# Another order of the items of an attention step, and scores five pairs ahead instead of three

### What is the reference?

```python
# L1_attn: linear position bias, causal
scores = jnp.einsum('bhqd,bhkd->bhqk', Q, K) / math.sqrt(hd)
scores = scores + alibi[None]
scores = jnp.where(causal[None, None], scores, -jnp.inf)
attn = jax.nn.softmax(scores, axis=-1)
out = jnp.einsum('bhqk,bhkd->bqhd', attn, V).reshape(B, S, D)
...
# L1_ffn, first part: rotary positions, 16 query heads over 4 key heads, causal
scores = jnp.einsum('bqhd,bkhd->bhqk', q, k) * scale
scores = jnp.where(causal[None, None], scores, jnp.finfo(scores.dtype).min)
probs = jax.nn.softmax(scores, axis=-1)
attn = jnp.einsum('bhqk,bkhd->bqhd', probs, v)
...
# then a mixture of 8 experts, two for each token
```

### Which lines change?

The string of 208 items is replaced by another with the same number of each item, and SLEAD becomes 5. Nothing else is edited. Two more score pairs are done ahead of the first step, and correspondingly fewer in the last; where the code counts from SLEAD (loads of the next operands and stores of empty rows on GpSimd), the counts move with it. In the old string the row turns stand at places 97, 122, 171 and 206 (from 0) and the output turns at 33, 75, 205 and 207; in the new one the row turns are at 90, 119, 154 and 206 and the output turns at 91, 121, 153 and 207.

```diff
-SLEAD = 3
+SLEAD = 5
...
 ORDER = (
-    "smsvsmssmsmvssmvvmsmsvmsmvsmmssvstsmvssmmvssmvsmsmvsmmvmssvmsmssmvmssmvsmsmtssvmsmvsmsmv"
-    "smsmsmvmmrmsmsvsmsvmssmsvmmsmvsmmvrsmvmsmvmsmsmsmvsmsmvsmsvmmsmvsmsmmsvmsmvsmsmsvmsrmvsm"
-    "smsmvmsmvssmvmsmsmvssmssmvvmstrt"
+    "smvsmsssmvmsmsvmsmvmsmvsmsmsmvmsmvssmsmvsmsvsmsmsvmsmvsmmvmssvmsmvssmvmsmsvsmsmvmsmmsmvs"
+    "mmrtsmsvsmmvsmsvmmsvssmsmsmvsmmrvtsmsvmmsmvsmssmvmsmsvsmmsmsmvmsstrmsmvsmsvmsmvsmvmssvms"
+    "ssmvmsmsmvmsmvmssvmssmsmsvvmssrt"
 )
```

### What does the profiler show before the change?

The page is one execution under the profiler, slowest core; times in us unless marked ns, Lnnn a source line. Parts: engine busy times, 40 slices in busy tenths (PEclk is TensorE's granted clock), DMA queues, the critical chain, the costliest instruction groups (busy, mean ns, idle before and its releaser), DMA issues. The chain is left out here.

```text
span 2821.0 us, 52669 instructions
## 1 busy us (share of the span) xinstructions
PE 2436.4 (86%) x17986; PEld 1230.1 (44%) x17987; DVE 1910.1 (68%) x4088; ACT 1509.8 (54%) x3293; POOL 469.5 (17%) x693
## 2 busy tenths in 40 slices
PE   3219995599999999999999999999998683999997
PEld 1115552244444444444444444444443562666664
DVE  4576763778888888888888988888893462222221
ACT  2103331077777777777777777777778341222221
POOL 0000000011111111111111111111000164222222
PEclk7559997599999999999999999999999896999999
DMA  1215667943344344323223213223110882333333
GB/s 55 103 37 161 205 193 175 91 75 73 64 72 82 64 70 80 67 55 62 48 47 62 56 38 66 52 46 62 32 36 23 264 290 68 67 67 67 67 67 64
DMA packets 167183, 238.07 MB, mean 84 GB/s; under 512 B 51872, under 2 KB 126768, under 8 KB 160928
## 3 DMA queue, kind: packets, MB, share of 16 engines
q0 software_dynamic: 36720, 105.84, 19.8%
q1 hardware_dynamic: 130256, 129.44, 17.5%
HBM read 111.80 MB, written 122.36 MB: 83 GB/s over the span
## 5 line engine op out<-in xcount | busy, mean ns | idle before, releaser
L1349 DVE TENSOR_REDUCE a_mx<-banks 128x1 f32<-128x512 f32 (+3 forms) x2560 | 1379.0, 603 | 229.0 <-PE banks L1156 109.6
L1305 ACT ACTIVATE a_p<-banks 128x512 f32<-128x512 f32 (+3 forms) x2560 | 1170.8, 544 | 362.0 <-PE banks L1171 234.8
L1156 PE MATMUL banks<-a_k,a_q 48*128 48x512 f32 (+7 forms) x2560 | 572.6, 448 | 87.2 <-DMA a_k<-aug_rows 49.1
L1268 PE MATMUL banks<-a_p,a_v 128*32 128x512 f32 (+3 forms) x5120 | 608.4, 552 | 2.6 <-ACT a_p L1305 1.9
L1171 PE MATMUL banks<-a_q,a_k 54*128 54x512 f32 (+7 forms) x2560 | 548.2, 438 | 38.0 <-DMA a_q<-a_mrow 25.8
L1156 PEld LDWEIGHTS banks<-a_k,a_q 52*128 52x128 f32 (+1 forms) x2560 | 259.4, 193 | 378.2 <-DVE a_mx L1349 245.0
L1171 PEld LDWEIGHTS banks<-a_q,a_k 54*128 54x128 f32 (+1 forms) x2560 | 248.2, 187 | 355.0 <-DVE a_mx L1349 245.8
L1903 PE MATMUL banks<-w,e_hT 128*128 x576 | 261.6, 597 | 1.5 <-ACT e_hT L1960 1.5
L2005 DVE TENSOR_TENSOR e_g<-e_silu,banks 128x512 f32<-128x512 f32 x72 | 49.5, 688 | 271.5 <-ACT e_silu L1966 271.5
L1960 ACT ACTIVATE e_hT<-banks 128x256 f32<-128x256 f32 x72 | 27.6, 383 | 344.4 <-PE banks L1892 344.4
L1268 PEld LDWEIGHTS banks<-a_p,a_v 128*32 128x32 f32 x5120 | 104.6, 108 | 154.5 <-issue 74.3
(11 more groups left out here) (232 smaller groups left out, 2048.4 us busy)
## 6 DMA issues: line engine op xcount, KB each, us to landing
expert_rows<-a_zeros POOLq DMA_DIRECT2D x132, 258.0 KB, 5.5
a_q<-qb_parts POOLq DMA_DIRECT2D x48, 256.0 KB, 4.8
e_x<-expert_rows SPq DMA_DIRECT2D x72, 129.0 KB, 3.0
a_q<-qa_parts POOLq DMA_DIRECT2D x36, 256.0 KB, 4.9
a_k<-ka_parts POOLq DMA_DIRECT2D x36, 256.0 KB, 6.3
expert_rows<-e_y SPq DMA_DIRECT2D x72, 128.0 KB, 2.1
qa_parts<-m_part SPq DMA_DIRECT2D x16, 512.0 KB, 4.8
ka_parts<-m_part SPq DMA_DIRECT2D x16, 512.0 KB, 4.3
```

Source lines behind the costliest of these rows:

```text
L1156: ins = pe.matmul(outs[j][:, 0:w], q_op[o][part, p, qt * P:(qt + 1) * P], k_op[o][part, kp, k0:k0 + w], start=True, stop=not diagonal)
L1268: ins = pe.matmul(ps_o[VW * h:VW * h + VW, c0:QB], v_op[o][:, kt, hk * VW:hk * VW + VW], prob[:, (n * GH + h) % NPB, c0:QB], start=(kt == ...
L1305: nc.scalar.activation(prob[:, (2 * n + j) % NPB, c0:QB], ps[(slot + j) % RING][:, c0:QB], ACT.Exp, scale=SCALE).then_inc(s_ex, 1)
L1349: v.tensor_reduce(mx[:, j, p, qt, k0 // WIDE:k0 // WIDE + 1], ps[banks[j]][:, 0:w], AX.X, ALU.max).then_inc(s_md, 1)
```

### What were the times without the change?

| | |
|---|---|
| time, median of 3 runs | 2825.3 us (2822.83 to 2830.57) |
| profiled execution: time, span | 2822.7 us, 2821.0 us |
| TensorE matmul busy | 2436.4 us, 86% |
| VectorE busy | 1910.1 us, 68% |
| ScalarE busy | 1509.8 us, 54% |
| max reductions, L1349, VectorE | 2560 of them, 1379.0 us |
| exponentials, L1305, ScalarE | 2560 of them, 1170.8 us |
| value products, L1268, TensorE | 5120 matmuls, 608.4 us |

### Did it help?

Change in run time: -2.4%.

The changed kernel takes 2758.61 us (2756.89 to 2760.47), beside 2827.77 us for the kernel before in the same comparison: a ratio of 0.9757, 95% interval 0.974 to 0.9775, or 69 us less. The forecast was 2804 us with a range of 2775 to 2832 us, so the direction was right and the size lies outside the range.

A forecast was written before the change was run, and what follows sets the result against it. The prediction took TensorE, helped by VectorE, to bound the attention stage, about 101 us a step over 16 steps. Its sum was 2825.3 - 18 - 3, about 2804 us, with a range of 2775 to 2832 us.

The forecast's parts named there:

- The wait would vanish: Attention stage: TensorE's one uncovered wait per step, for row maxima returning by DMA, 1.7 us a step, should go.
- the other three row turns: Attention string: they keep 50 and more items before their scores, and no new one comes close.
- It vanishes because more items lie between the row turn and its score: Query block 3: row turn 21 items ahead of its score instead of 12, some 4 us more.
- The wait was priced at 27 us, its bare length: Attention stage: removing the row-maxima wait gains 16 x 1.7 = 27 us, before a third is taken off.
- A third of the wait would come back as waits for banks: Attention stage: VectorE, 87 of 100 busy, has 13 us slack a step; a third of 27 us is taken off.
- The rival of the forecast: Attention steps: denser string gains 1 us of bank waits each beyond the wait removed; about 2841 us; slower chance 0.19.
- What two more score pairs ahead give, put at 3 us: Attention stage: smallest distance from score pair to value product rises from 6 to 7 items, easing exponential waits; 3 us.

### Why the forecast had the direction right and the size wrong

**The main cause.** Once a step, in 15 of the 16 steps, TensorE stood idle some 1.7 us for the row maxima of the fourth query block, and in the 9 us behind each of these waits its granted clock fell to half for part of the time. The new string with its lead ends both. With the old string untouched and only the operand loads issued two score pairs later, the kernel took 2777.5 us beside 2823.7 us, and between 700 and 2000 us the wait for the rows was the only wait of TensorE's matmuls that went. That is 46 of the 69 us, two thirds.

**The wait would vanish: right.** It was read as the one uncovered wait of each step, and after the change it is gone. (The prediction gives the other three row turns 50 and more items of distance; they have 46 to 76 in the old string and 48 to 77 in the new one, and none of their scores waits.)

**It vanishes because more items lie between the row turn and its score: wrong as a reason.** With the new string and the turn back at 12 items ahead (the loads then come nine places behind it), no wait came and the time was 2764.2 us. What made the rows late in 14 of the steps was a collision. Two stores of 8 KB go out over 1.27 us, and 0.6 us after the first is issued come two loads for the step after next, of 256 KB each in the first attention, with 258 KB of zeros behind them. In the step at 1024 us the packets of the first store pass at 1025 us and those of the second only at 1028 us, while in a step without loads the two stores pass in successive microseconds. The new string moves both: the row turn goes from place 97 to 90, and the score pair behind which the loads are issued from place 101 to 108, so that 18 places lie between turn and loads in place of four. Either move is enough in the old string: 2777.5 us with the loads later, 2783.4 us with the turn six places earlier. The lead of 5 has no part in it, for the loads keep their place in the string whatever the lead is; on the old string it left them 0.6 us behind the first store, and the wait grew to 3.6 us a step. The Trainium skill, "DMA: Bandwidth & Descriptors", section "Queues, rings and completion order", says that each DMA engine takes turns between the queues that have work for it, a whole packet at a time. By that rule a small store on one queue is slowed by a load on another; the trace agrees, with a score that starts without a wait 4.7 us after the copy of the rows where no load was near, and after 6.7 us, 2.1 of them waited, where one was.

**The wait was priced at 27 us, its bare length: this is the term that failed.** The mechanism left out was the clock. After a wait the windows of 4 us read 0.69 and 0.89 of the full clock, or 0.74, 0.50 and 0.91 in another step; the lower level is 1.2 GHz. That is 1.7 to 3.4 us more a step, 2.2 us on the mean of 14 steps; of it 1.7 us a step came back when the wait was taken away (3.38 us in all, 1.71 us of them the wait). So the term put at 27 us, and at 18 us after a deduction, was worth 46 us. With the wait filled with unused matmuls the kernel took 2804.0 us beside 2825.7 us and the clock stayed at 1.00, so the clock by itself was worth about 22 us. The mean of 0.98 in the stage stood in the row that the forecast was made from, and the forecast does not use it. The Trainium skill, "TensorE: Matmul & The Clock Gate", section "HAM oscillation — how this bites in real kernels", tells of a kernel whose wait for a DMA in each tile puts the array back to the low clock each time; the granted clock here agrees, falling behind each of the 15 waits. Where that section gives the waits of its kernel as about 3 to 5 us, these were of 1.5 to 2.1 us, and the clock fell all the same.

**A third of the wait would come back as waits for banks: wrong.** With the loads later nothing came back; the other waits of the matmuls were 12.7, 3.6 and 3.2 us against 12.3, 3.4 and 3.0 us. VectorE at 87% of the time was taken for nearly full, but it had been standing still in the same gap (0.00 us busy in 1029 to 1030 us), and after the change it works 91% of the time. The rival of the forecast, 1 us more of waits for banks in each step of a denser string, did not come either: the step became 4.5 us shorter.

**What two more score pairs ahead give, put at 3 us: too small for what was left.** The gain beside the wait is about 20 us. Between the old string with later loads and the new kernel lie 0.9834 and 0.9757 of the time before. The steps account for most: 99.03 against 97.94 us, over 16 steps 17 us. The trace offers the value products' weight loads, which waited 52 us for exponentials in 1300 us with the old string and 20 us with the new one, but the run with the new string and a lead of 4 was 34 us slower with that wait unchanged at 23 us. So which waits this last third comes from stays open. The lead isn't a gain by itself: on the old string it made the kernel 208 us slower.

### What carries over to other kernels?

An idle gap of TensorE costs its length plus what the granted clock loses behind it, so read the windows just after a wait, not only the wait; in this kernel the two were about equal. When a small transfer on the critical path is late, look at which large ones are issued within a microsecond of it before giving it more distance: moving the large ones took one digit of the code and gave two thirds of what the new order and lead gave. A lead and the order of items that was made for it are one setting, and neither is to be judged without the other.

### What did the runs show of the hardware?

Behind each of 15 idle gaps of TensorE of 1.5 to 2.1 us the granted clock fell to half for part of the next 9 us, and with 2.14 us of matmuls with an unused result in place of the gap it stayed at 1.00. The second of two 8 KB stores passed some 2 us later when another engine issued 512 KB of loads (and 258 KB of zeros behind them) from 0.6 us after the first: its packets came in the third microsecond behind those of the first instead of the next one, and the score that needs the rows started 6.7 us after their copy, where without loads it started after 4.7 us and had not waited.
